# Routed experts: the scalar and vector engine copy the next block's turned rows one step later

**Profiler page.** How to read it: one execution, slowest core, us unless ns; L and a number is a source line. 1 busy time by engine, 2 the same in 40 slices (tenths; PEclk the granted TensorE clock), 3 DMA queues, 4 the chain that set the end, 5 groups by cost and what they waited for, 6 DMA issues and landing times. The chain is left out here.

```text
span 4247.5 us, 76243 instructions
## 1 busy us (share of the span) xinstructions
PE 3703.2 (87%) x28076; PEld 3161.8 (74%) x28076; DVE 2097.8 (49%) x5261; ACT 1934.0 (46%) x3854; POOL 1170.1 (28%) x1514
## 2 busy tenths in 40 slices
PE   6989888779999599899788888884999999995989
PEld 4666666569999498788677777773777777774878
DVE  3343444376666434433344444445666666665333
ACT  1233434344444343444455555552655555554454
POOL 0111211133333301154134334332334343432000
PEclk7576989789999799999899999996999999998999
DMA  6555766200000200200234344335999898892000
GB/s 144 122 127 122 156 134 144 67 13 0 0 0 0 96 1 20 70 1 15 94 98 119 100 109 120 95 84 139 224 206 210 202 206 203 206 204 58 0 30 30
DMA packets 338963, 421.55 MB, mean 99 GB/s; under 512 B 49840, under 2 KB 317616, under 8 KB 330176
## 3 DMA queue, kind: packets, MB, share of 16 engines
q1 hardware_dynamic: 314848, 389.04, 37.5%
q0 software_dynamic: 23808, 28.43, 3.5%
HBM read 242.26 MB, written 175.32 MB: 98 GB/s over the span
## 5 line engine op out<-in xcount | busy, mean ns | idle before, releaser
L2475 DVE TENSOR_REDUCE t_nmax<-t_natural 128x2 f32<-128x384 f32 x384 | 206.1, 551 | 434.1 <-PE t_natural L2241 433.9
L2389 ACT ACTIVATE t_pT<-t_flipped 128x384 f32<-128x384 f32 x384 | 181.1, 485 | 495.7 <-PE t_flipped L2259 495.4
L3033 ACT ACTIVATE a_bias_p<-a_bias_p,a_nmin 128x192 f32<-128x192 f32 x768 | 319.3, 470 | 106.2 <-DVE a_nmin L3150 105.6
L48 PE MATMUL rt_acc<-rt_w_hi,rt_hid_hi 128*128 128x256 f32 x864 | 256.0, 296 | 101.5 <-DVE rt_hid_lo L1949 101.5
L1796 POOL DMA_INDIRECT h<-rt_outb,rt_table x108 | 192.2, 1780 | 463.1 <-PE rt_banks L50 351.4
L1602 DVE TENSOR_TENSOR moe_hid_lo<-moe_hid,moe_hid_hi 128x512 fp32r<-128x512 f32 x192 | 136.2, 711 | 347.7 <-ACT moe_hid L1441 347.7
L1439 ACT ACTIVATE moe_hid_hi<-moe_banks,moe_b_now 128x512 fp32r<-128x512 f32 x192 | 132.4, 690 | 317.7 <-PE moe_banks L50 317.2
L48 PEld LDWEIGHTS rt_acc<-rt_w_hi,rt_hid_hi 128*128 128x128 f32 x864 | 169.4, 196 | 132.3 <-DVE rt_hid_lo L1949 124.8
L3150 DVE CUSTOM_DVE_ANT_0 a_bias_p<-a_natural,a_bias_p 128x192 f32<-128x192 f32 x768 | 228.2, 354 | 73.7 <-PE a_natural L2845 70.8
L49 PE MATMUL rt_acc<-rt_w_lo,rt_hid_hi 128*128 128x256 f32 x864 | 251.9, 292 | 0.0
L50 PE MATMUL rt_acc<-rt_w_hi,rt_hid_lo 128*128 128x256 f32 x864 | 250.3, 290 | 0.0
(11 more groups left out here) (358 smaller groups left out, 11419.4 us busy)
## 6 DMA issues: line engine op xcount, KB each, us to landing
rt_w_raw<-in_moe_w SPq DMA_DIRECT2D x54, 1024.0 KB, 5.2
skew_s<-a_rband SPq DMA_DIRECT2D x64, 768.0 KB, 4.6
a_punsk<-skew_p SPq DMA_DIRECT2D x128, 381.0 KB, 6.2
a_bias_p<-skew_s SPq DMA_DIRECT2D x256, 96.0 KB, 4.0
skew_p<-a_bias_p SPq DMA_DIRECT2D x256, 96.0 KB, 2.6
stack<-t_q SPq DMA_DIRECT2D x192, 112.0 KB, 2.3
stack<-t_k SPq DMA_DIRECT2D x192, 112.0 KB, 2.3
t_qs<-stack SPq DMA_DIRECT2D x64, 336.0 KB, 5.4
```

The lines of the kernel that those rows point to most:

```text
L48: pe.matmul(out, lh, rh, start=start and k == 0, stop=False, skip_group_check=skip)
L2389: act.activation(out, flipped[:, u % 2, 0:GT].rearrange("p (i q) -> p i q", i=2), ACT.Exp).then_inc(exp_done, 1)
L2475: dve.tensor_reduce(out, natural[:, u % 2, 0:GT].rearrange("p (i k) -> p i k", i=2), AX.X, ALU.max, negate=True).then_inc(max_done, 1)
L3033: act.activation(tile, tile, ACT.Exp, bias=nmin[:, n % 2, t, 2 * i + e:2 * i + e + 1], scale=-1.0).then_inc(exp_done, 1)
```

**Starting point.**

| what | value |
| --- | --- |
| time, median of 3 runs | 4210.87 us (4202.05 to 4211.21) |
| the profiled execution's own time | 4249.72 us |
| its span in the trace | 4247.5 us |
| PE busy | 3703.2 us (87%) |
| DVE busy | 2097.8 us (49%) |
| ACT busy | 1934.0 us (46%) |
| granted TensorE clock, mean | 0.917 |
| transposes and products of the routed experts (`rt_banks`), first and last start | 2086.0 and 2869.8 us |

**Computes.**

```python
weights = jax.nn.softmax(x @ gate_w + gate_b, axis=-1)
topk_w, topk_i = jax.lax.top_k(weights, K)                      # K = 2 of E = 4 experts
rh = jax.nn.relu(jnp.einsum('bsd,edf->bsef', x, rw1) + rb1)     # D = 256 -> F = 1024
eo = jnp.einsum('bsef,efo->bseo', rh, rw2) + rb2                # F = 1024 -> O = 256
gathered = jnp.take_along_axis(eo, topk_i[..., None], axis=2)
routed = (gathered * topk_w[..., None]).sum(axis=2)
```

**Change tried.** The copies `high` and `low` of the rows that the matrix engine turned in step `s` stand behind the hidden copies of step `s + 1` rather than those of step `s`. One weight piece of the vector engine moves from step 3 to step 1.

```diff
-        LOW_AT = {1: [(0, 0)], 3: [(0, 1)], 4: [(0, 2)], 5: [(0, 3)], 6: [(1, 0), (1, 1)], 7: [(1, 2), (1, 3)]}
+        LOW_AT = {1: [(0, 0), (0, 1)], 4: [(0, 2)], 5: [(0, 3)], 6: [(1, 0), (1, 1)], 7: [(1, 2), (1, 3)]}
...
-                for _, b_x, k in turns_at(s):
+                for _, b_x, k in turns_at(s - 1) if s > 0 else ():
                     high(b_x, k)
...
-                for _, b_x, k in turns_at(s):
+                for _, b_x, k in turns_at(s - 1) if s > 0 else ():
                     low(b_x, k)
```

**Outcome.** New time over old: 0.9678, so faster.

| | before | after |
| --- | --- | --- |
| time, median of 4 runs | 4208.35 us (4202.05 to 4211.21) | 4078.43 us (4059.38 to 4125.05) |
| ratio after / before | | 0.9678, 95% interval 0.9616 to 0.974 |
| profiled execution: own time, span | 4249.72 us, 4247.5 us | 4125.05 us, 4123.2 us |
| stage of the routed experts (first to last start of the hidden copy `rt_hid`) | 778.1 us | 627.3 us |

The ratios in this document leave out launches more than 1.5% above the fastest of their kernel, such as the profiled one of after (4125.05 us), so they are not the quotients of the medians. The kernel is faster by 130 us in the medians. The stage that was changed is shorter by 150.8 us in the traces, while the whole spans differ by 124.3 us only: the profiled execution of after was slower in its first 860 us, long before the change acts.

The account below looks back on a forecast made before the run. The matrix engine was taken to set the pace in the routed experts, held up by waits for hidden rows. From 4210.9 us, 100 us of waits and 30 us of lower clock came off: 4081 us, between 4050 and 4140.

Parts of the forecast that it names:

- The sum: Whole kernel: 4210.9 - 100 - 30 = 4081 us, between 4050 and 4140.
- The cause of the waits: Routed experts, steps 1 and 2: order, not load; the scalar engine's turned-row copy stands ahead of the next hidden copies.
- the wait term: Routed experts: both matrix engine waits for the hidden remainder, 101.5 us over 26 blocks, go; about 100 us saved.
- The clock term: Routed experts: 30 us of work at the lower clock level comes back once the waits are gone.
- The side terms: Routed experts: vector engine's step 1 weight pieces, 0.7 us each, fit idle time; later bank release might slow to 4226 us.
- The later release of the banks: Routed experts: two banks released later could make waits of 4.4 us per block, time 4226 us; chance of slower 0.02.

**Why the prediction was right, and which term was too small.**

The prediction was 4081 us, in a range of 4050 to 4140; measured were 4078.43 us in the median against 4208.35 us before, and a ratio of 0.9678 (0.9616 to 0.974), so 3.2% less. The main cause is the order of the copies: with the scalar and the vector engine both emptying the banks in the order of filling, the matrix engine no longer waits, and the stage of the routed experts (from its first to its last hidden copy) takes 627.3 instead of 778.1 us. The direction and the mechanism held. The sum came out closer than its terms.

**The cause of the waits: right, but told by one half.** The prediction said that the scalar engine's copy of the turned rows stood ahead of the next hidden copy, though the matrix engine makes the turned rows only after the second layer of that step, and that the matrix engine's two waits per block for the hidden remainder (the vector engine's copy) would go. They did: its wait fell from 101.5 to 0.7 us, and it is busy in all of the stage's 627.3 us. What the prediction did not say is that the vector engine's order was nearly as much to blame. With the scalar order changed alone the stage took 688.3 us, with the vector order alone 701.3 us, with both 627.3 us, and before 778.1 us. A reader of the groups by line could have seen it: in before the vector engine was idle for 223.7 us until a hidden copy before its turned-row copies, longer than the scalar engine before its own (188.2 us); the count that it waited on numbers the banks in the order of filling.

**The size of the wait term: too small, 100 us for 121 us.** This is the step that missed. The prediction took the matrix engine's recorded idle time before the second layers, 101.5 us, as the price of the waits. With the waits filled by products that nobody reads, so that the clock stayed up while the copies kept their old order, the stage took 748.4 us, which is 121.1 us more than with the change. Two things were left out. At each wait the products before it run out and those after it start anew, without overlap. A block of before whose clock never fell lasted 28.06 us, a block of after 23.39 us, which is 4.67 us less; of these 4.16 us were recorded waits (2.38 and 1.78 us), and in the other 0.5 us the matrix engine was busy for longer with the same products, as with the first one after a wait, which lasts 0.39 us instead of 0.28 us. That is 13 us over 26 blocks. And where the clock fell in step 2, the slower products took up part of the wait in step 3: it was as short as 0.87 us in such blocks, but 1.78 us where the clock stayed up, so the recorded 101.5 us stand for about 108 us (26 x 4.16).

**The clock term: right in its cause, and near in size partly by luck, 30 us for 29.7 us.** The prediction held that the lower level came from the waits and cost about 30 us. It had 47 us from the mean granted clock and took off a part for the waits that it did not work out. With the waits filled, the granted clock was 1.00 instead of 0.95, and the stage was 29.7 us shorter, 778.1 to 748.4 us, although 416 products had been added. The Trainium skill, "TensorE: Matmul & The Clock Gate", section "HAM oscillation — how this bites in real kernels", describes a loop that waits about 3 to 5 us once per tile and pays for the clock's return every time. The trace agrees with the pattern, but shorter waits were enough here: the clock fell in 24 of the 26 blocks that have the waits, in 17 of them at the wait of 2.38 us in step 2 and in 7 only at the one of 1.8 us in step 3.

**The sum: 151 us in the stage, 130 us in the medians.** The two terms are the two steps from before over the kernel with filled waits to after, 29.7 and 121.1 us, so they add up to the 150.8 us of the stage by construction; the three parts named above, 101.5, about 7 and 13 us, come to the 121 us by another way. The medians differ by 130 us, which is what was predicted, but by luck, since the stage gave 20.8 us more: the launches of after ranged from 4059.38 to 4125.05 us, the two fastest being 147 to 149 us below the median of before. The profiled one lost 28.1 us before the last value product of the token attention started, in code that the change does not touch; the other launches left no trace, so it is not shown where they lost time. A kernel with the change but with the weight piece in its old step, whose stage took the same 627.2 us, had a median of 4068.33 us against 4217.83 us for the kernel before on its chip.

**The side terms: right.** The piece of weights moved from step 3 to step 1 was said to fit into idle time of the vector engine; put back, it left the stage at 627.2 us. The later release of the banks, named as one of the strongest ways to a slower kernel, cost nothing: from the first to the last hidden copy of the stage the matrix engine has no idle time (627.30 of 627.30 us).

So the main cause of the measured gain is the order of two copies on the scalar and on the vector engine: 121.1 of the 150.8 us are the waits themselves, 29.7 us the lower clock that the waits brought. The Trainium skill, "TensorE: Matmul & The Clock Gate", section "Architectural detail: the array is 16× 32×32, not 1× 128×128", calls the queues of the scalar and vector engine strict FIFO. By that rule the trace agrees: in before the scalar engine was idle for 5.39 us before a turned-row copy at 2400.17 us, although the last product of the next hidden rows had started at 2393.98 us, and it took them up only behind that copy, at 2400.66 us.

**What to carry to other kernels.**

Where several engines empty one ring of banks, let each empty it in the order in which it is filled: a copy that is queued ahead of work already ready holds up everything behind it, and a count numbered by filling makes the next engine wait for both. Look at the idle time before the copy that stands in the way, on each engine of the chain, for a fix on one of them brings only a part. And price a wait of the matrix engine by the length of the loop at either clock level: here 101.5 us of recorded idle time were worth 150.8 us.

**What the runs showed of the hardware.**

- Waits of different length had different effects on the granted clock. With waits of 2.38 us in step 2 and 0.87 to 1.78 us in step 3 of a block the stage had 0.95; with 1.21 and 0.60 us, or 1.17 and 1.18 us, per block it had 1.00. In 17 blocks the fall came at the end of the first wait or within 1.4 us of it, in 7 at the end of the second or within 1.2 us of it, where that one was 1.8 us long. Which of the waits is needed for the fall was not tried apart.
- In two of the 26 blocks of before the clock stayed at 1.00 in spite of a wait of 2.38 us and one of about 1.8 us. They lasted 28.0 and 28.1 us; a neighbour with the fall lasted 29.3 us (2392.39 to 2421.70).
- The first 860 us, with the same instructions in every kernel, varied most between the six traces. The last value product started at 827.3 us in the trace of before, at 855.4 us in that of after, and at 782.8 us with the scalar order alone, while from there to the start of the routed experts' hidden copies all six took 1263.8 to 1266.4 us. Why the clock is granted differently there stays open.
